# Mixer stage: a fourth buffer for du*B, conv taps one scan later with input tiles in alternating banks, turned gate product evacuated in two gaps

## What was changed

- `db` has four buffers instead of three, with a ring and a wait of their own. To make room in SBUF, `xn` becomes the same tile as `x_in`, and `xhatT` the same tile as `dt_in`.
- Since `xn` now lies in `x_in`, the load of the next `x_in` waits until the last transpose of `xn` is evacuated (`xnT1`, in the last state of a chunk) instead of until the normalisation has been done (in the last state but one).
- The three conv taps on VectorE stand after scans 1, 2, 3 of a state instead of after scans 0, 1, 2.
- The input tiles `xi0..xi3` alternate between the two banks; `out0..out3` lie in the other one each time.
- `yT0`, `yT1`, `xhT0` and `rt0` are evacuated between decays 2 and 3 of their state (`EVAC_M`) instead of after decay 3.

```diff
-        EVAC_B = [[], [], ["yT0", "yT1", "yT2", "yT3"], ["out0"],
+        EVAC_B = [[], [], ["yT2", "yT3"], ["out0"],
                   ["out1"], ["out2"], ["out3"], [],
                   ["dti0"], ["dti1"], ["dt0"], ["dt2"],
-                  ["xhT0", "xhT1"], ["rt0", "z2"], ["z3"], ["xnT0", "xnT1"]]
+                  ["xhT1"], ["z2"], ["z3"], ["xnT0", "xnT1"]]
-        BANK = dict(... xi0=0, out0=1, xi1=0, out1=1, xi2=0, out2=1, xi3=0, out3=1, z0=0, bc=1, ...)
+        BANK = dict(... xi0=0, out0=1, xi1=1, out1=0, xi2=0, out2=1, xi3=1, out3=0, z0=0, bc=1, ...)
+        EVAC_M = [["yT0", "yT1"] if s == 2 else ["xhT0"] if s == 12 else ["rt0"] if s == 13 else [] for s in range(NS)]
...
-            xn = sb1("xn", [P, TT, D])
+            xn = x_in
...
-            db = [sb1(f"db{k}", [P, IB, TC]) for k in range(3)]
+            db = [sb1(f"db{k}", [P, IB, TC]) for k in range(NDB)]      # NDB = 4
...
-            xhatT = sb1("xhatT", [P, KD, TC])
+            xhatT = dt_in
...
                         if ahead and q + 2 > 0:
-                            sp.wait_ge(xn_ready, (q + 2) * TT)
+                            evacuated(sp, q - 1, "xnT1")
                             sp.dma_start(x_in[:], x_rows[row_of(q + 2)]).then_inc(x_loaded, 16)
...
-                        wait(pool, scan_done, scans(q, s - 3))
-                        pool.tensor_tensor(db[ring(q, s)][:], du[par][:],
+                        wait(pool, scan_done, scans(q, s - NDB))
+                        pool.tensor_tensor(db[ahead_ring(q, s)][:], du[par][:],
...
                             if units:
                                 decay(q, par, s, 2)
+                            for name in wanted(EVAC_M[s], q):
+                                evacuate(q, name)
+                            if units:
                                 decay(q, par, s, 3)
...
-                                if pre and 3 <= s < 7 and i < SPILL:
-                                    tap(s - 3, i)
+                                if pre and 3 <= s < 7 and i > 0:
+                                    tap(s - 3, i - 1)
```

More of the change, by code:

```diff
@@ L184, in mixer_moe @@
                   ["dt3"], ["z1"], ["rt1"], []]
-        EVAC_B = [[], [], ["yT0", "yT1", "yT2", "yT3"], ["out0"],
+        EVAC_B = [[], [], ["yT2", "yT3"], ["out0"],
                   ["out1"], ["out2"], ["out3"], [],
                   ["dti0"], ["dti1"], ["dt0"], ["dt2"],
-                  ["xhT0", "xhT1"], ["rt0", "z2"], ["z3"], ["xnT0", "xnT1"]]
-        BANK = dict(uT0=0, uT1=1, yT0=0, yT1=1, yT2=0, yT3=1, xi0=0, out0=1, xi1=0, out1=1, xi2=0, out2=1, xi3=0,
-                    out3=1, z0=0, bc=1, dti0=0, dti1=1, ct=0, dt0=1, dt1=0, dt2=1, dt3=0, xhT0=1, xhT1=0, z1=1,
+                  ["xhT1"], ["z2"], ["z3"], ["xnT0", "xnT1"]]
+        BANK = dict(uT0=0, uT1=1, yT0=0, yT1=1, yT2=0, yT3=1, xi0=0, out0=1, xi1=1, out1=0, xi2=0, out2=1, xi3=1,
+                    out3=0, z0=0, bc=1, dti0=0, dti1=1, ct=0, dt0=1, dt1=0, dt2=1, dt3=0, xhT0=1, xhT1=0, z1=1,
                     rt0=0, z2=1, rt1=0, z3=1, xnT0=0, xnT1=1)
+        EVAC_M = [["yT0", "yT1"] if s == 2 else ["xhT0"] if s == 12 else ["rt0"] if s == 13 else [] for s in range(NS)]
         ORDER = [name for s in range(NS) for name in MID[s] + END[s]]
-        assert ORDER == [name for s in range(NS) for name in EVAC_A[s] + EVAC_B[s]]
+        assert ORDER == [name for s in range(NS) for name in EVAC_A[s] + EVAC_M[s] + EVAC_B[s]]
         def kind_of(name):
@@ L244, in ring, with ahead_ring @@
             return (q * NS + s) % 3
+        NDB = 4
+        def ahead_ring(q, s):
+            return (q * NS + s) % NDB
         def scans(q, s, i=IB - 1):
@@ L883, in scan @@
                             dve.wait_ge(da_ready, scans(q, s, i))
-                            dve.tensor_tensor_scan(h[ring(q, s)][:, i, :], dx[i % 2][:], db[ring(q, s)][:, i, :],
+                            dve.tensor_tensor_scan(h[ring(q, s)][:, i, :], dx[i % 2][:], db[ahead_ring(q, s)][:, i, :],
                                                    carry[:, par, s, i:i + 1], ALU.mult, ALU.add
```

## The program it belongs to

```python
def selective_scan(u, delta, A, B, C, D):
    def step(prev_x, inp):
        delta_t, B_t, u_t = inp
        dA = jnp.exp(jnp.einsum('bi,is->bis', delta_t, A))
        dB_u = jnp.einsum('bi,bs,bi->bis', delta_t, B_t, u_t)
        x_t = dA * prev_x + dB_u
        return (x_t, x_t)
    _, states = lax.scan(step, init, (delta_T, B_T, u_T))
    return jnp.einsum('lbis,lbs->lbi', states, C_T) + u_T * D
xz = layernorm(inputs) @ W_in          # 256 -> 2 * 512
x, z = jnp.split(xz, 2, axis=-1)
x = silu(causal depthwise conv of x, 4 taps, + conv_b)
dt_in, Bm, Cm = jnp.split(x @ W_x, [256, 256 + 16], axis=-1)
dt = softplus(dt_in @ W_dt + b_dt)
y = selective_scan(x, dt, A, Bm, Cm, ones) * silu(z)
x1 = inputs + y @ W_out                # then layernorm, router and experts
```

## Baseline

| what | value |
|---|---|
| time, median of 3 runs | 1399.39 us (1397.6 to 1404.1) |
| the profiled execution: its time, its span | 1402.45 us, 1400.5 us |
| mean granted TensorE clock | 0.852 |
| busy VectorE / GpSimd / TensorE / ScalarE | 1158.7 / 1048.8 / 981.1 / 780.1 us |
| VectorE scans, 512 of them | 639.0 us busy, 1270 ns each |
| GpSimd db, 128 of them | 580.0 us busy, 4532 ns each |
| load of bb, issue to landing, median | 3.4 us |

### Profiler output for the unedited kernel

The page is one execution under the profiler, slowest core; times in us unless marked ns, Lnnn a source line. Parts: engine busy times, 40 slices in busy tenths (PEclk is TensorE's granted clock), DMA queues, the critical chain, the costliest instruction groups (busy, mean ns, idle before and its releaser), DMA issues. The chain is left out here.

```text
span 1400.5 us, 15728 instructions
## 1 busy us (share of the span) xinstructions
PE 981.1 (70%) x5193; PEld 688.7 (49%) x5193; DVE 1158.7 (83%) x1518; ACT 780.1 (56%) x1372; POOL 1048.8 (75%) x580
## 2 busy tenths in 40 slices
PE   3745875876787587757866775777655633799996
PEld 1223444443554354445444544544544512599995
DVE  1148898988989888989888999989999458799885
ACT  2444674565457546844764675467555220388884
POOL 0078889879978997897989789979999110368884
PEclk8868987998889789978997898899686755999998
DMA  3021112122111211131221131112122060377762
GB/s 110 2 79 57 47 54 68 48 70 92 57 60 55 83 57 61 44 106 45 74 80 57 46 103 47 57 60 81 57 76 73 16 256 0 92 223 249 252 190 35
DMA packets 72901, 116.30 MB, mean 83 GB/s; under 512 B 11722, under 2 KB 50292, under 8 KB 68596
## 3 DMA queue, kind: packets, MB, share of 16 engines
q1 hardware_dynamic: 65396, 106.38, 23.2%
q0 software_dynamic: 7168, 8.66, 3.4%
q10 hardware_dynamic: 256, 0.26, 0.1%
HBM read 101.64 MB, written 13.37 MB: 82 GB/s over the span
## 5 line engine op out<-in xcount | busy, mean ns | idle before, releaser
L884 DVE TENSOR_TENSOR_SCAN h<-dx,carry,db 128x512 f32<-128x512 f32 x512 | 639.0, 1270 | 106.7 <-POOL db L455 63.8
L455 POOL TENSOR_TENSOR db<-du,bb 128x2048 f32<-128x2048 f32 x128 | 580.0, 4532 | 17.9 <-DMA bb<-b_scratch 17.1
L624 ACT ACTIVATE dx<-dt,a_sb 128x512 f32<-128x512 f32 x512 | 346.8, 688 | 320.5 <-DVE h L884 319.9
L715 PE MATMUL hT<-ident,h 128*128 128x128 f32 x1280 | 227.7, 325 | 219.5 <-DVE h L884 113.8
L715 PEld LDWEIGHTS hT<-ident,h 128*128 128x128 f32 x1280 | 176.5, 167 | 306.9 <-DVE h L884 147.0
L465 POOL TENSOR_TENSOR h<-h,cc 128x1024 f32<-128x1024 f32 (+1 forms) x128 | 232.7, 1818 | 65.4 <-ACT carry L618 65.3
L841 DVE SCALAR_TENSOR_TENSOR y<-hT,c_tok,y 128x512 f32<-128x512 f32 x296 | 214.7, 727 | 1.2 <-PE hT L715 1.1
L733 PE MATMUL acc<-ident,h 128*128 128x128 f32 x768 | 120.2, 299 | 11.8 <-POOL h L465 11.8
L733 PEld LDWEIGHTS acc<-ident,h 128*128 128x128 f32 x768 | 103.7, 157 | 40.5 <-issue 23.2
L808 PE MATMUL mm<-xnT,w_in_sb 128*128 128x512 f32 x128 | 83.6, 788 | 55.3 <-DVE conv L875 54.6
L875 DVE SCALAR_TENSOR_TENSOR conv<-mm,vecs,conv 128x512 f32<-128x512 f32 x96 | 70.9, 739 | 45.3 <-ACT conv L649 45.0
(11 more groups left out here) (204 smaller groups left out, 1553.0 us busy)
## 6 DMA issues: line engine op xcount, KB each, us to landing
bb<-b_scratch SPq DMA_DIRECT2D x128, 256.0 KB, 3.4
raw<-in_L_ffn_fc_weight_dram SPq DMA_DIRECT2D x32, 1024.0 KB, 7.3
cc<-b_scratch SPq DMA_DIRECT2D x128, 128.0 KB, 2.9
x_in<-in_L_attn_inputs_dram SPq DMA_DIRECT2D x8, 512.0 KB, 4.1
x_res<-in_L_attn_inputs_dram SPq DMA_DIRECT2D x8, 512.0 KB, 5.3
out_dram<-x_res SPq DMA_DIRECT2D x8, 512.0 KB, 4.0
xhat_dram<-xhat SPq DMA_DIRECT2D x8, 512.0 KB, 4.0
b_all<-in_L_ffn_fc_bias_dram SPq DMA_DIRECT2D x1, 2048.0 KB, 20.8
```

The costliest lines, as they stand in the source:

```text
L455: pool.tensor_tensor(db[ring(q, s)][:], du[par][:], bb[s % NBB][:].unsqueeze(1).broadcast_to([P, IB, TC]), ALU.mult).then_inc(db_ready, 1)
L624: act.activation(dx[i % 2][:], dt[par][:, i, :], ACT.Exp, scale=a_sb[:, i, s:s + 1]).then_inc(da_ready, 1)
L715: last = pe.transpose(hT[(n - 1) % 2][:, i * P:(i + 1) * P], h[ring(q, s)][:, i, t * P:(t + 1) * P], ident[:])
L884: dve.tensor_tensor_scan(h[ring(q, s)][:, i, :], dx[i % 2][:], db[ring(q, s)][:, i, :], carry[:, par, s, i:i + 1], ALU.mult, ALU.add).then ...
```

## Forecast, written ahead of the run

VectorE was taken to bound the mixer, idling only about 65 us from 260 to 1050 us. The sum 1399 - 16 - 13 - 4 + 32 = 1398 us was stated as 1400 us, range 1386 to 1418.

## Timing with the edit

Change in run time: -0.69%.

| kernel | median us | runs | range |
|---|---|---|---|
| before | 1402.79 | 10 | 1397.6 to 1405.46 |
| changed | 1391.77 | 10 | 1388.08 to 1396.91 |

The ratio is 0.9931, 95% interval 0.9915 to 0.9948: faster by 0.7%, 10 to 11 us. The profiled execution of the changed kernel happened to be the slowest of its ten (span 1395.2 us against 1400.5 us before), so the two traces account for 5.3 us of it.

What follows compares the result with a forecast made beforehand.

Steps and rivals of the forecast that it cites:

- The loss: At chunk borders, x_in, bb and db come late: 5.9 us at each of five, about 3 us into the first, 32 us.
- the gains: Over the whole kernel: 16 us from tap waits, 13 us from the preparation at q=-1, 4 us from two evacuations.
- The fourth db buffer brings nothing: On GpSimd: its own order keeps it never more than three states ahead, so the fourth buffer gains nothing.
- The preparation of the first chunk wins 13 us: At q=-1: alternating banks overlap product, evacuation and taps of four tiles, an estimated gain of 13 us.
- The taps' waits in the chunks: On VectorE, 260 to 1050 us: 13.6 us of tap waits vanish, about 16 us with the chunks at the edge.
- Two evacuations moved ahead of decay 3 win 4 us: On ScalarE: the next state's decay wait shortens by perhaps 0.6 us a chunk, 4 us in all.
- The chance given to a slower kernel: Whole kernel slower by over 0.5%: chance 0.30; about 1412 us if late bb costs 32 us and first-chunk preparation returns nothing.

## Looking back

### Why the prediction was wrong

The forecast was no change, 1400 us (the changed kernel took 1391.77 us against 1402.79 us), from 33 us of gains against 32 us of loss. The loss was right (31 us), the gains were forecast too small (42 us). The sum started from 1399 us, the median of three runs; ten runs gave 1402.79 us, so the ratio, 0.9931 where 1.000 was forecast, is the fair measure.

**The main cause of the outcome.** Two effects, each three to four times as large as the result, stand against each other. Alternating banks with later taps (and divided evacuations) take 42 us off: with these alone the kernel took 1360.7 us, ratio 0.9705. Making room for the fourth buffer by laying xn into x_in puts 31 us back: undoing it took the changed kernel from 1391.77 to 1360.7 us, and adding it alone to the kernel before made that 1430.89 us, ratio 1.0179. What is left is 0.9931. Of the gain the banks are the larger part. With the buffer part in every kernel, the old banks, taps and evacuations took 1430.89 us; with alternating banks and divided evacuations 1406.32 us, 24.6 us less; with the later taps too, which is the changed kernel, 14.6 us less again. The later taps pay only with alternating banks: on the old ones the later taps and the divided evacuations took 1438.99 us, 8 us more than with everything old. There the next input product must wait until the later taps have read the shared bank.

**The loss, 5.9 us at each of five borders and 3 us at the first, 32 us: right.** The late load of x_in was to hold back x_res and the bb load behind it, and with them db. The waits of VectorE for db at the five borders were 8.75, 9.59, 9.48, 10.51 and 8.78 us, against 3.2 to 3.4 us without the late load: 5.5 to 7.3 us each, 30.7 us in all. Put alone into the kernel before, the buffer part cost 27.5 us at the five borders and 1.9 us at the first.

**The fourth db buffer brings nothing: right.** With three buffers and the rest as changed the kernel took 1390.61 us, against 1391.77 us with four. GpSimd's next db follows a multiplication that itself waits for the scans of the state that the third buffer would wait for.

**The preparation of the first chunk wins 13 us: right, a little less.** Without the late load the first scan came at 78.67 us instead of 89.95 us, 11.3 us earlier; in the other traces with alternating banks it came at 77.03 to 80.23 us. With the old banks in the changed kernel this gain was gone (93.57 us).

**The taps' waits in the chunks, 13.6 us in the stretch that was read and about 16 us in all, are what the new banks and taps win there: this is the step that failed.** With the 4 us of the evacuations the chunks were to win 20 us. Without the buffer part the first scan of chunk 5 came 619.04 us after that of chunk 0 (78.67 to 697.71), in the kernel before 644.86 us (89.95 to 734.81): 25.8 us won in five chunks, 5.2 us each, and 7.8 us more up to the last gate product, 33.6 us in all. This trace is the fastest of its kernel's four runs, 5.6 us under their median; between the medians, 42 us apart, an estimate of 29 us is left for the chunks (42.1 - 11.3 - 1.9).

What VectorE waited for between the first scan and the last gate product shows what was left out. The waits of taps themselves were 20.0 us and went to nothing: 6.4 us of them lay in the first two chunks, ahead of the stretch that was read. Besides, the waits for decays fell from 30.6 to 24.6 us and those for TensorE's turned states from 13.3 to 7.1 us, 12 us in all, where the forecast had only the 4 us of the evacuations. In one chunk, first of the kernel before and then of the one without the buffer part, it looks like this:

```profile
DVE h L884 <- ACT dx L624: 4.6, 4, 1.8
DVE h L884 <- POOL db L455: 4.0, 2, 3.7
DVE conv L875 <- ACT conv L649: 3.5, 3, 1.2
DVE h L884 <- PE hT L715: 1.4, 1, 1.4
```

```profile
DVE h L894 <- POOL db L462: 3.7, 2, 3.4
DVE h L894 <- ACT dx L634: 2.8, 4, 1.2
DVE h L894 <- PE hT L725: 0.7, 1, 0.7
```

The forecast took only the line that names the tap. But an input product that waits for a bank also holds up TensorE, which turns the states, and ScalarE, which evacuates it between two decays. In the kernel before TensorE waited 73.3 us in 32 places for taps to leave the shared bank; with alternating banks and no buffer part it was 2.4 us in 3 places. So the shared bank was also behind waits that name other work.

**Two evacuations moved ahead of decay 3 win 4 us: wrong in sign, as far as measured.** With all evacuations back in their old places the changed kernel took 1385.79 us, 6 us less. The wait after state 2 that they were to shorten did shrink: with the old places it stood in four of the five chunks before chunk 5 (0.72 to 1.19 us), with the new in one (0.90 us, in the changed kernel). But in state 13 ScalarE now waits for the router's product ahead of a decay that a scan needs: 3.00 us in five of seven chunks, where the granted clock around the product was 0.50 to 0.59, and 1.69 us in two, where it was 1.00. In the kernel with three buffers and the same evacuations, two chunks with the long wait took 132.7 and 132.6 us and two with the short one 130.2 and 130.1 us. Without the late load the long wait stood in one chunk of seven, so the divided evacuations probably cost less there; that kernel with the old evacuations was not run.

**Left out:** the output products of the last chunk, 1.9 us faster because they alternate between the banks too. VectorE waited 2.47 us for each but the first in the kernel before and 1.73 us in the changed one, and 2.47 us again when the old banks were put back.

The chance given to a slower kernel, 0.30, leaned on the gain of the first chunk failing; it did not.

### What to carry to other kernels

Before buying a buffer with room from elsewhere, ask which wait it takes away: if another operation in the same engine's program order already waits for the same event, it takes away none, and the tile that gave the room may hold up a load that heads an in-order queue. The price was here not the transfer but all that stood behind it in the queue. When a product waits for a shared bank in a fixed program order, count the waits of everything that the waiting engine does next, not only the line that names the bank; and do not put an evacuation that nobody needs soon ahead of an operation on the critical path.

### What the runs showed that was not expected

- Moves that belong together are not a sum: undoing the banks cost 47 us and undoing the taps 14.6 us, together more than the 39 us that banks, taps and evacuations bring with the buffer part in place (1430.89 to 1391.77 us).
- In five of seven chunks of the changed kernel the router's product stood in a stretch with a lowered granted clock (0.50 in the 4 us around it at 312 us), in which its first half took 1.89 us instead of 1.04 us just where ScalarE waited for it. With the old evacuations none of the six chunks that were read had the low clock there, and without the buffer part one of seven had it.
